# Six node units moved from the edge pass into hop 2, with later output units and a crossing-segment sum from chained values

**Profile.** The page is one execution under the profiler, slowest core; times in us unless marked ns, Lnnn a source line. Parts: engine busy times, 40 slices in busy tenths (PEclk is TensorE's granted clock), DMA queues, the critical chain, the costliest instruction groups (busy, mean ns, idle before and its releaser), DMA issues. The chain is left out here.

```text
span 1669.9 us, 21871 instructions
## 1 busy us (share of the span) xinstructions
PE 1300.2 (78%) x5794; PEld 798.9 (48%) x5794; DVE 1435.3 (86%) x2664; ACT 1014.8 (61%) x2692; POOL 1200.1 (72%) x1185
## 2 busy tenths in 40 slices
PE   4888888989989868887854877775877999677770
PEld 3666666666666535554531333332333444455550
DVE  6888888899999849999998999995657887899990
ACT  4988998699999835555534555554555655233330
POOL 7777777677777067777727777775777777777776
PEclk8999999799999967889877899997999999888786
DMA  4455554466666459999976888885354555466640
GB/s 134 104 126 116 127 128 122 123 158 163 165 169 155 105 141 300 332 333 336 332 264 232 305 305 306 306 305 170 97 163 140 149 150 152 137 175 176 178 120 16
DMA packets 282081, 313.82 MB, mean 188 GB/s; under 512 B 169106, under 2 KB 198666, under 8 KB 269671
## 3 DMA queue, kind: packets, MB, share of 16 engines
q1 hardware_dynamic: 225030, 246.39, 47.4%
q0 software_dynamic: 56928, 66.04, 15.4%
HBM read 214.54 MB, written 161.32 MB: 225 GB/s over the span
## 5 line engine op out<-in xcount | busy, mean ns | idle before, releaser
L597 POOL DMA_INDIRECT state<-state_hop,slot_of_src x392 | 394.7, 1007 | 125.7 <-issue 111.3
L841 PE MATMUL bank<-product,ident 128*128 128x512 f32 (+1 forms) x800 | 378.8, 630 | 130.0 <-DVE product L1201 130.0
L770 ACT ACTIVATE bank<-state,norm 128x512 f32<-128x512 f32 x392 | 259.5, 684 | 237.2 <-DMA state<-state_hop,slot_of_src 191.7
L1201 DVE TENSOR_TENSOR product<-bank,queries 128x512 f32<-128x512 f32 x392 | 263.5, 684 | 81.4 <-ACT bank L770 81.1
L841 PEld LDWEIGHTS bank<-product,ident 128*128 128x128 f32 x800 | 159.2, 204 | 348.0 <-issue 180.9
L573 POOL DMA_INDIRECT row_of_src<-node_rows,pos_int x196 | 195.3, 996 | 114.3 <-issue 57.3
L559 POOL DMA_INDIRECT x_edges<-in_x,dst_tiles x196 | 211.7, 1080 | 64.4 <-issue 59.4
L559 POOL DMA_INDIRECT x_edges<-in_x,src_tiles x196 | 199.1, 1016 | 62.7 <-issue 59.4
L613 POOL DMA_INDIRECT out<-rows,dst_out x196 | 192.9, 984 | 59.7 <-issue 52.4
L1407 DVE SCALAR_TENSOR_TENSOR acc<-acc,same_as_before,bank 128x512 f32<-128x512 f32 x196 | 144.0, 735 | 12.0 <-ACT bank L770 11.6
L1195 DVE SCALAR_TENSOR_TENSOR acc<-acc,same_as_before,bank 128x512 f32<-128x512 f32 x196 | 143.5, 732 | 0.0
(11 more groups left out here) (220 smaller groups left out, 2815.9 us busy)
## 6 DMA issues: line engine op xcount, KB each, us to landing
state_hop<-acc SPq DMA_DIRECT2D x96, 1024.0 KB, 4.6
x_nodes<-in_x SPq DMA_DIRECT2D x49, 256.0 KB, 4.1
src_row<-in_src_row SPq DMA_DIRECT2D x49, 256.0 KB, 3.6
out<-out_rows SPq DMA_DIRECT2D x49, 256.0 KB, 4.1
dst_row<-in_dst_row SPq DMA_DIRECT2D x49, 256.0 KB, 3.7
kv_rows<-kv SPq DMA_DIRECT2D x49, 256.0 KB
gg<-head_sums SPq DMA_DIRECT2D x98, 128.0 KB
kv_back<-kv_rows SPq DMA_DIRECT2D x49, 256.0 KB
```

Source lines behind the costliest of these rows:

```text
L597: pool.indirect_dma_start(out=mg[u % 4][:, k, :], out_offset=None, in_=d_m[hop - 1], in_offset=bass.IndirectOffsetOnAxis(ap=sidx[:, t:t + ...
L770: act.activation(pw[t % len(pw)][:, :], mg[u % 4][:, k, :], ACT.Copy, scale=wn12[:, t:t + 1]).then_inc(weighted, 1)
L841: ins = ten.matmul(ph[:, 0:k * D].rearrange("p (c j) -> p c j", j=HD), ident[:, :], part, start=(r == 0), stop=(r == HD - 1))
L1201: vec.tensor_tensor(ihj(pr[u // 2 % 2][:, u % 2 * EH + t % EH, :]), ihj(pw[t % len(pw)][:, :]), over_j(Q[:, t, :]), ALU.mult).then_inc(mul ...
```

**Old kernel.**

| what | value |
|---|---|
| median of 3 runs | 1673.93 us (1671.36 to 1675.3) |
| profiled execution, its own time | 1671.71 us |
| its span in the trace | 1669.9 us |
| busy: PE, DVE, ACT, POOL | 1300.2, 1435.3, 1014.8, 1200.1 us |
| gathers of edge sources and destinations (392) | 3.7 to 536.9 us |
| gathers of rows for hop 0 (196) | 593.3 to 847.0 us |
| gathers of states, hops 1 and 2 (392) | 876.2 to 1406.1 us |
| scatters of node rows (196) | 1407.4 to 1658.7 us |

**Computes.**

```python
def block1(x, src, dst):                       # x + relu(MLP(h + sum over edges of relu(h[src])))
    h = relu(layernorm(x))
    agg = segment_sum(relu(h[src]), dst)
    return x + relu(relu((h + agg) @ W1 + b1) @ W2 + b2)

def block2(x, row, col, ef, norm):
    h = relu(layernorm(x))
    Q, K, V = relu(h @ Wq + bq), h @ Wk + bk, h @ Wv + bv
    hidden = V * hopwise[0]
    for hop in range(3):
        if hop == 0:
            Kj = relu(K[row] + ef)
            M = segment_sum(norm * outer(Kj, V[row]), col)
            K = segment_sum(norm * Kj, col)
        else:
            M = segment_sum(norm * M[row], col)
        H = einsum('nhi,nhij->nhj', Q, M)
        H = H / max(1, sqrt(sum((H / sqrt(8)) ** 2, -1)))
        hidden += hopwise[hop + 1] * H
    return x + hidden
```

**Change tried.** Six of the 49 node units leave the edge pass (node ticks 61, 73, 85, 93, 95 and 97 are left empty) and run in hop 2 at ticks E0 + 1, 5, ... 21. For these six the two normalisations are done by ScalarE, one activation for each of 8 rows a partition, in place of two passes of VectorE each; they use other banks. The output steps begin at tick E0 + 34 and come every second tick up to the end of hop 2, so that 9 instead of 14 lie in it. The sum for a segment that crosses partitions was a VectorE product of a mask with each group of head sums and a 512-wide matmul; now ScalarE copies the chained values of the output unit with a mask as scale, and the matmul is 256 wide.

```diff
-for g in range(E0 + 10, E0 + 3 * CU):
-    if (g >= E0 + CU + 2 or (g - E0) % 3 == 1) and len(F_STEP) < CU + 7:
+for g in range(E0 + 34, E0 + 3 * CU):
+    if (g >= E0 + CU + 2 or g % 2 == E0 % 2) and len(F_STEP) < CU + 7:
         F_STEP[g] = len(F_STEP) - 3
...
-DENSE_TICKS = [2 * m + 1 for m in range(DU)]
+DL = 6
+DE = DU - DL
+DENSE_TICKS = [t for t in range(1, 98, 2) if t not in (61, 73, 85, 93, 95, 97)] + [E0 + 1 + 4 * i for i in range(DL)]
...
         gh, gm = ring("g", [P, 2 * EH, D], 2, s_hops), ring("g_first", [P, EH, D], 2, s_hops)
...
@@ scalar
+                m = DENSE_AT.get(g - 1)
+                if m is not None and m >= DE:
+                    wait(act, turned1_d, m - 1)
+                    for k in range(HT):
+                        ins = act.activation(zd[m % 2][:, k, :], xn[m % RX][:, 0, k, :], ACT.Relu,
+                                             bias=qp[:, 5, k:k + 1], scale=qp[:, 4, k:k + 1])
+                    ins.then_inc(normed_d, 1)
+                m = DENSE_AT.get(g - 9)
+                if m is not None and m >= DE:
+                    wait(act, turned2_d, m - 1)
+                    for k in range(HT):
+                        ins = act.activation(h1d[m % 2][:, k, :], x1d[m % R1][:, 0, k, :], ACT.Relu,
+                                             bias=qp[:, 5, HT + k:HT + k + 1], scale=qp[:, 4, HT + k:HT + k + 1])
+                    ins.then_inc(h1_d, 1)
...
-                        if hop == 2:
-                            wait(act, masked, m - 1)
...
+                    wait(act, summed_x, u - 1)
+                    for k in range(EH):
+                        t = u * EH + k
+                        ins = act.activation(gm[u % 2][:, k, :], gg[u % RB][:, HOPS - 1, k, :], ACT.Copy,
+                                             scale=at_x[:, t:t + 1])
+                    ins.then_inc(masked, 1)
@@ tensor
+                    ten.wait_ge(masked, u + 1)
...
+                    ten.matmul(pxx[:, 0:W], ident[:, :], flat(gm[u % 2][:, :, :]), start=(u == 0),
+                               stop=(u == CU - 1), skip_group_check=True).then_inc(summed_x, 1)
@@ vector
-                if m is not None:
+                if m is not None and m < DE:
                     vec.wait_ge(scaled, STAT_NO[g - 1] + 1)
                     wait(vec, turned1_d, m - 1)
...
-                        vec.tensor_tensor(gm[m % 2][:, 0:k, :], gh[m % 2][:, 0:k, :],
-                                          first[:, 2 * EH * m:2 * EH * m + k].unsqueeze(2).to_broadcast([P, k, D]),
-                                          ALU.mult).then_inc(masked, 1)
```

More of the change, by code:

```diff
@@ L62 @@
 F_STEP = {}
-for g in range(E0 + 10, E0 + 3 * CU):
-    if (g >= E0 + CU + 2 or (g - E0) % 3 == 1) and len(F_STEP) < CU + 7:
+for g in range(E0 + 34, E0 + 3 * CU):
+    if (g >= E0 + CU + 2 or g % 2 == E0 % 2) and len(F_STEP) < CU + 7:
         F_STEP[g] = len(F_STEP) - 3
 END = max(F_STEP)
-DENSE_TICKS = [2 * m + 1 for m in range(DU)]
+DL = 6
+DE = DU - DL
+DENSE_TICKS = [t for t in range(1, 98, 2) if t not in (61, 73, 85, 93, 95, 97)] + [E0 + 1 + 4 * i for i in range(DL)]
+assert len(DENSE_TICKS) == DU
 NORMS = [(0, 1), (1, 2)] + [(u, min(u + 2, CU)) for u in range(2, CU, 2)]
@@ L221, in gnn @@
         first, same = sb("in_first", [P, T]), sb("same_as_before", [P, T])
+        at_x = sb("last_in_first", [P, T])
         wn12, sidx, tmp = sb("norm12", [P, T]), sb("slot_of_src", [P, T], I32), sb("prep_tmp", [P, T])
@@ L278, in gnn @@
         s_hops = ExitStack()
-        gh, gm = ring("g", [P, 2 * EH, D], 2, s_hops), ring("g_first", [P, 2 * EH, D], 2, s_hops)
+        gh, gm = ring("g", [P, 2 * EH, D], 2, s_hops), ring("g_first", [P, EH, D], 2, s_hops)
         crow, xrow = sb("carry_rows", [P, MW], F32, s_hops), sb("first_state", [P, MW], F32, s_hops)
@@ L312, in turn2_bank, with out_bank @@
         def turn2_bank(m):
-            return bank[7] if m < LATE else bank[6]
+            return bank[7] if m < LATE else bank[6] if m < DE else bank[1]
+        def out_bank(m):
+            return pvd if m < DE else bank[2]
         LATE = len([t for t in DENSE_TICKS if t + 10 <= B0 + 7])
@@ L392, in load_x @@
                 wait(sync, x1_d, m - RX + 1)
+                if m == DE:
+                    for b in range(3):
+                        sync.wait_ge(m1_kept[b], states_kept(b))
                 sync.dma_start(xn[m % RX][:, 0, :, :], dense_rows(x, m)).then_inc(x_in[m % RX], 16)
@@ L926, in _ @@
                     wait(ten, res_d, m)
-                    rows_out(pvd, hT2d, Wv, 1, HT // 2, mm3_d)
+                    if m >= DE:
+                        ten.wait_ge(x1_d, min(m + 2, DU))
+                    rows_out(out_bank(m), hT2d, Wv, 1, HT // 2, mm3_d)
                 m = DENSE_AT.get(g - 2)
@@ L938, in _ @@
                     wait(ten, x1_d, m)
+                    if m >= DE:
+                        ten.wait_ge(res_d, m - 1)
                     rows_out(pbd, a1d, W2, 0, HT // 2, mm2_d)
@@ L947, in _ @@
                     wait(ten, copied2_d, m)
+                    if m >= DE:
+                        ten.wait_ge(relued_d, min(m + 2, DU))
                     turn_dense(turn2_bank(m), h1d[m % 2], turned2_d)
@@ L952, in _ @@
                     wait(ten, copied1_d, m)
+                    if m == DE:
+                        ten.wait_ge(multiplied, T)
                     turn_dense(ptd, zd[m % 2], turned1_d)
@@ L1010, in _ @@
                         if hop == 2 and m == 0:
-                            ten.wait_ge(res_d, DU)
+                            ten.wait_ge(multiplied, T)
                         for r in range(HD // 2 if hop == 1 and m == GROUPS - 2 else HD):
                             head_sum(hop, m, r)
-                    m = COPY_AT.get(u - 3) if hop == 2 else None
-                    if m is not None:
[L1016 to L1021, removed]
                 f = F_STEP.get(g)
@@ L1056, in _ @@
                     ins.then_inc(added, 1)
+                    ten.wait_ge(masked, u + 1)
+                    if u == 0:
+                        ten.wait_ge(crow_set, 2)
+                    ten.matmul(pxx[:, 0:W], ident[:, :], flat(gm[u % 2][:, :, :]), start=(u == 0),
+                               stop=(u == CU - 1), skip_group_check=True).then_inc(summed_x, 1)
             ten.wait_ge(chained, T)
@@ L1120, in prep_out @@
                 own.add(vec.tensor_copy(slot_x[:, :], pcol[:, 1:2]))
+                own.add(vec.tensor_tensor(at_x[:, 0:T - 1], first[:, 0:T - 1], first[:, 1:T], ALU.subtract))
+                own.add(vec.tensor_copy(at_x[:, T - 1:T], first[:, T - 1:T]))
                 step(vec.tensor_scalar(tmp[:, :], lastf[:, :], -float(NO_ROW), float(NO_ROW), ALU.mult, ALU.add))
@@ L1236, in _ @@
                     wait(vec, out_kept[m % 2], landed(m - 2, m % 2, 2))
-                    vec.tensor_tensor(flat(rd[m % 2][:, :, :]), pvd[:, :], flat(x1d[m % R1][:, 0, :, :]), ALU.add).then_inc(res_d, 1)
+                    vec.tensor_tensor(flat(rd[m % 2][:, :, :]), out_bank(m)[:, :], flat(x1d[m % R1][:, 0, :, :]), ALU.add).then_inc(res_d, 1)
                 m = DENSE_AT.get(g - 5)
@@ L1332, in _ @@
                         vec.wait_ge(x1_kept[b], landed(AU - 1, b, R1E))
-                    vec.wait_ge(res_d, DU)
+                    vec.wait_ge(res_d, DE)
                     own.add(vec.memset(accz[2][:, EH - 1, :], 0.0))
@@ L1497, in xstep @@
                 vec.wait_ge(x_steps, n[0])
-            vec.wait_ge(summed_x, GROUPS)
-            step(vec.tensor_reduce(gx[:, HOPS - 1, :], pxx[:, :].rearrange("p (k f) -> p f k", f=D), AX.X, ALU.add))
+            vec.wait_ge(summed_x, CU)
+            step(vec.tensor_reduce(gx[:, HOPS - 1, :], pxx[:, 0:W].rearrange("p (k f) -> p f k", f=D), AX.X, ALU.add))
             vec.wait_ge(x_pe, 1)
```

**Forecast.** VectorE was taken to bound the edge pass, then GpSimd, which sets the time from hop 2 to the end. 34 us saved less 12 lost gave 22 us gained: 1652 us, range 1637 to 1667.

**Outcome.** About level: a run takes 0.42% less time than it did.

The changed kernel takes 1664.78 us (median of 5 runs, 1663.79 to 1666.33) against 1673.38 us before (5 runs, 1670.99 to 1675.3): 8.6 us less, ratio 0.9958 with a 95% interval of 0.9945 to 0.9971. The profiled execution took 1666.23 us, its span is 1664.4 us, 5.5 less than the 1669.9 of before.

The account below looks back on a forecast made before the run.

Parts of the forecast that it names:

- VectorE bounds the edge pass and loses 39 us there: Edge pass: VectorE, busy 49.2 of 50 us, is the limit; six node units of 6.5 us moved out take 39 us off.
- GpSimd becomes the limit after 31 us, and a few more come after its last gather, so 34 are saved: Edge pass: 392 gathers at 1.28 us take 502 us instead of ending at 537; with lighter last ticks, 34 us saved.
- The term of 31: Edge pass: some 31 us gained up to GpSimd's last gather, by issuing 39 gathers in 50 us.
- the few more: End of the edge pass: a few us beyond the 31, from lighter ticks after the last gather.
- The ring of four states lets GpSimd run on through hop 2: Hop 2: ScalarE and TensorE near full with the six units, but four state units in a ring let GpSimd run on.
- the prediction's other side: Hop 2: in-order waits of ScalarE and TensorE hold the gathers, 40 us back, about 1680 us; chance of slower 0.06.
- The last rows come late, 12 us lost: Tail: five more output steps make the last rows 4 us late, TensorE ends hop 2 about 8 us later; 12 lost.
- 8 were for TensorE's reaching the end of hop 2 later: Hop 2: TensorE, with an output step every second tick instead of every third, reaches its end about 8 us later.

**Why the prediction was right in direction and wrong in size.**

The prediction was 1652 us, 22 us gained; measured were 1664.8 and 8.6. The main cause: moving six node units out of the edge pass shortened it by about 20 us, not 34, because ScalarE and GpSimd stood close behind VectorE; the hops and the tail then gave back 15, not 12.

- **VectorE bounds the edge pass and loses 39 us there: right.** VectorE's busy time from 320 us to the end of the pass fell from 260.5 to 220.4 us, 40 us. In the kernel before, taking 41 us off ScalarE, 64 us off GpSimd, or both, moved the whole by nothing (1674.75, 1673.51 and 1671.57 us beside 1674.34, 1673.58 and 1672.96). The Trainium skill, Perfetto Trace Analysis, Identifying the Most-Contended Engine, calls the engine with the highest occupancy the most contended and has it optimised first; in the kernel before these traces agree, with VectorE at 98%.
- **GpSimd becomes the limit after 31 us, and a few more come after its last gather, so 34 are saved: the step that failed.** The edge pass closed up by 20.4 us in the profiled pair. The term of 31 measured 9.1 us (the last gather started at 527.8 instead of 536.9 us), the few more measured 11.3. Two things were wrong in it.
  - The 31 us took GpSimd as held back by VectorE, with 37 gathers in 50 us, and free to issue 39. It was not waiting: between 350 and 500 us of the kernel before, 108 gathers of 117.4 us and the 0.30 us before each fill the whole 150 us, with no wait for another engine, and after the change 111 gathers of 116.5 us fill it as well. The gathers themselves were longer than in hop 2. Between 300 and 540 us 39 of 168 took over 1.15 us before, and 25 of 169 after. A gather of a destination came every 1.36 us after the change, 263.3 to 527.8 us for 196, not every 1.28.
  - ScalarE, at 47.3 us of 50, was not looked at. By the move it lost 248.2 - 228.3 = 19.9 us, half of VectorE's. Over 12 ticks in which one node unit was missing, the edge units came 3.3 us closer (67.3 to 64.0 us), although VectorE had 6.5 us less to do. With 35 us taken off ScalarE it was 5.1 us there, with 49 gathers fewer again 3.4. In the last 20 edge units either relief alone was no help (98.9 and 98.3 us against 94.8), and both together gave 88.7. So the whole took 1666.97 us with ScalarE relieved, 1668.7 with fewer gathers, and 1657.7 with both. ScalarE and GpSimd stand at nearly the same limit, and VectorE is close behind both. How much TensorE adds is open: its granted clock between 350 and 500 us fell from 1.00 to 0.95, and no run relieved it.
- **The ring of four states lets GpSimd run on through hop 2: wrong.** Hops 0 to 2 took 6.9 us more, with 13.8 us of GpSimd waiting for ScalarE to free states, of which two waits took 4.0 us each. Without the six units the stretch was 9.2 us shorter and the whole kernel took 1656.8 us. ScalarE was busy only 183.5 of 252.6 us in hop 2, but it waited 22.2 us, in order, for VectorE's statistics of the node units, a wait that the kernel without the units does not have, and states stood behind it. That is the mechanism of the prediction's other side, with 7 to 9 us instead of 40. No run separates this wait from the work of the small activations, which stand in the same queue.
- **The last rows come late, 12 us lost: about the right size, the wrong place.** The tail gave back 8.0 us, but at its start: the first unit of rows was finished at 1390.1 us, 4 us before its scatter, the next two at 1401.7 and 1412.4, and GpSimd waited 3.2 and 5.5 us for them. The last rows were not late: they started at 1640.7 us, 8.7 before the first of their own scatters at 1649.4. The prediction took rows of the first units as lying ready at the end of hop 2; with the later output steps they were not. The later steps alone, in the kernel before, cost 12.6 us (1686.97 beside 1674.34). Of the 12 us, 8 were for TensorE's reaching the end of hop 2 later, given without a working: its last sums of hop 2 came 10.9 us earlier than before (1407.8 instead of 1418.7), where the edge pass had given 20.4, so 9.5 were lost.
- **The new crossing sum had no term of its own.** With the old sum put back the changed kernel took 1680.4 us, slower than the kernel before: without this part the change loses. With it VectorE is busy 14.3 us less over the whole kernel (1411.9 instead of 1426.2). That it helps by relieving the ticks in which hop 2 and the first rows compete is argued, not shown.

The parts, by stretch: -20.4 in the edge pass, +6.9 in the hops, +8.0 in the tail, together -5.5 in the profiled pair; the medians say -8.6.

**What to carry to other kernels.**

Before pricing a move off the fullest engine, take the busy time of every engine in that stage, before and after: the gain ends at the second one, and two that are nearly equal hide each other, so that relieving each alone can show nothing. Check that an engine taken as held back shows waits at all: an issue rate can also be low because its instructions are longer there. Work put into a stage with idle time can still cost by its waits, where an in-order engine also feeds the queue that sets the pace. When finished pieces are consumed by a stream that runs ahead, compare the first pieces' times with it, not only the last.

**What was not expected of the hardware.**

Most gathers of GpSimd take 1.00 us, but in the edge pass before, once in every two ticks, one takes about 1.46 and the next 1.29. Both overlap a VectorE comparison with two operands in SBUF (same_dst). From the timeline of that kernel:

```profile
447.10 0.68 DVE L1220 TENSOR_TENSOR same_dst<-dst_row,dst_tiles_float 128x512 f32<-128x512 f32 x1
...
447.20 1.45 POOL L559 DMA_INDIRECT x_edges<-in_x,dst_tiles  x1 [0.31 <-issue]
...
448.76 0.63 DVE L1220 TENSOR_TENSOR same_dst<-dst_row,dst_tiles_float 128x512 f32<-128x512 f32 x1
...
448.96 1.29 POOL L559 DMA_INDIRECT x_edges<-in_x,dst_tiles  x1 [0.30 <-issue]
```

It costs about 0.75 us in every 11 us. Between 300 and 540 us all 39 gathers over 1.15 us overlap such a comparison. The Trainium skill, SBUF — State Buffer, SBUF: two separate sides, states that VectorE and GpSimd share a port pair which one instruction holds alone. That would fit these gathers, but in the changed kernel 21 of 42 such comparisons meet only gathers of about 1.00 us, products of two operands meet them too, and no run separated it.

Small activations are dear on ScalarE: 71 of 128x64 took 25.3 us back to back in the edge pass before, 0.36 us each, against 0.68 us for 128x512. The Trainium skill, ScalarE: Activation LUTs, Step-by-step: what each stage is for, gives 0.833 ns an element once the pipe is full, by which 64 elements would be an estimated 0.05 us; the trace's 0.36 is mostly what each instruction costs by itself. In hop 2 a unit's 16 activations take ScalarE 5.5 us (2.76 and 2.75) for what took VectorE four passes of 0.68, 2.7 us.
